# The second layer norm of the last attention moved from GpSimd to VectorE, in two-source operations

## The edit

The second norm is split otherwise between the engines. Behind the variance VectorE at once computes (sum less mean) times gain; when GpSimd's root is there, VectorE multiplies by it and adds the bias, into `X1`. GpSimd's two operations of this norm go. The buffer of the sum is single, that of the product with the gain double. The first norm's output is written as a two-source operation too, its second factor broadcast along the row.

```diff
@@ -1307,9 +1307,8 @@
         z_o1 = area(D)
         z_o = [area(D) for _ in range(2)]
         z_oT = [chunks(97) for _ in range(2)]
-        xs = [area(D) for _ in range(2)]
-        x2n = [area(D) for _ in range(2)]
-        x2g = area(D)
+        xs = area(D)
+        x2g = [area(D) for _ in range(2)]
         z_x2T = [chunks(97) for _ in range(2)]
         z_stats, z_mv2 = area(6), [area(2) for _ in range(2)]
         z_eps2, z_rstd2 = area(1), [area(1) for _ in range(2)]
@@ -1677,16 +1676,21 @@
 
                 n, i, t = rows_of(m), m % 2, tile_z(m)
                 v.wait_ge(z_op_done, m)
-                chain.link(v.tensor_tensor(xs[i][0:n], PS[0:n, 2, 0:D], X1[0:n, t], ALU.add))
-                chain.link(v.bn_stats(z_stats[0:n], xs[i][0:n]))
-                v.bn_aggr(z_mv2[i][0:n], z_stats[0:n]).then_inc(z_var2, 1)
+                wait(v, z_x2n, m - 1)
+                chain.link(v.tensor_tensor(xs[0:n], PS[0:n, 2, 0:D], X1[0:n, t], ALU.add))
+                chain.link(v.bn_stats(z_stats[0:n], xs[0:n]))
+                aggregated = v.bn_aggr(z_mv2[i][0:n], z_stats[0:n])
+                aggregated.then_inc(z_var2, 1)
+                v.wait_ge(z_var2, m)
+                v.scalar_tensor_tensor(x2g[i][0:n], xs[0:n], z_mv2[i][0:n, 0:1], ROW("ln1_g")[0:n], ALU.subtract, ALU.mult)\
+                    .then_inc(z_x2n, 1)
 
             def normed(m):
                 n, i = rows_of(m), m % 2
                 v.wait_ge(z_rstd2_ready, m)
-                wait(v, z_x2_ready, m - 2)
-                v.tensor_scalar(x2n[i][0:n], xs[i][0:n], z_mv2[i][0:n, 0:1], z_rstd2[i][0:n], ALU.subtract, ALU.mult)\
-                    .then_inc(z_x2n, 1)
+                v.wait_ge(z_x2n, m)
+                v.scalar_tensor_tensor(X1[0:n, tile_z(m)], x2g[i][0:n], z_rstd2[i][0:n], ROW("ln1_b")[0:n], ALU.mult, ALU.add)\
+                    .then_inc(z_x2_ready, 1)
 
             def logits(m):
                 n = rows_of(m)
@@ -1749,8 +1753,8 @@
                     layer_norm_stats(v, chain, HT[:, t], c_stats, c_mv[i], z_var)
                 elif stage == "norm":
                     v.wait_ge(z_rstd, u + 1)
-                    v.tensor_scalar(X1[:, t], HT[:, t], c_mv[i][:, 0:1], c_rstd[i], ALU.subtract, ALU.mult)\
-                        .then_inc(z_src, 1)
+                    v.scalar_tensor_tensor(X1[:, t], HT[:, t], c_mv[i][:, 0:1], c_rstd[i].broadcast_to([P, D]), ALU.subtract,
+                                           ALU.mult).then_inc(z_src, 1)
                 if u == 0:
                     continue
                 if u == ALL and stage in ("pT", "pv", "oT"):
@@ -1828,13 +1832,6 @@
                 chain.link(g.tensor_scalar(z_eps2[0:n], z_mv2[i][0:n, 1:2], EPS_LN, None, ALU.add))
                 g.tensor_tensor(z_rstd2[i][0:n], z_eps2[0:n], c_minus_half[0:n], ALU.pow).then_inc(z_rstd2_ready, 1)
 
-            def scaled(m):
-                n, i = rows_of(m), m % 2
-                g.wait_ge(z_x2n, m)
-                wait(g, z_x2_ready, m - 1)
-                chain.link(g.tensor_tensor(x2g[0:n], x2n[i][0:n], ROW("ln1_g")[0:n], ALU.mult))
-                g.tensor_tensor(X1[0:n, tile_z(m)], x2g[0:n], ROW("ln1_b")[0:n], ALU.add).then_inc(z_x2_ready, 1)
-
             g.wait_ge(set_up, 4)
             g.wait_ge(loaded["later"], 16 * 3)
             for stage, u in bodies(ORDER_Z, NZ):
@@ -1866,8 +1863,6 @@
                                     p_c[i].unsqueeze(2).broadcast_to([P, H, HD]), ALU.mult).then_inc(z_own_ready, 1)
                 elif stage == "oproj":
                     root2(u)
-                elif stage == "norm2":
-                    scaled(u)
 
 
 
```

## What the kernel has to compute

```python
def _L1_ffn_ref(src, ...):          # src: 32 images x 65 tokens x 192
    Q, K, V = ...                   # 12 heads of 16
    logits = einsum('bqhd,bkhd->bhqk', Q, K) * scale
    logits = gamma * _zscore_last(logits, T)
    attn = einsum('bhqk,bkhd->bqhd', softmax(logits), V).reshape(B, T, D)
    attn = attn @ Wo.T + bo
    x = (s - mean(s)) * rsqrt(var(s) + 1e-5) * ln1_g + ln1_b      # s = src + attn
    gate_scores = softmax(x @ Wg.T + bg)                          # routes x to experts
    ...
```

## Where the time went without the edit

| | |
|---|---|
| median of 3 runs | 1129.78 us (1126.61 to 1134.77) |
| profiled execution: time, span | 1135.57 us, 1133.8 us |
| mean granted TensorE clock | 0.795 of full |
| TensorE matmul / weight load busy | 76% / 60% |
| VectorE / ScalarE / GpSimd busy | 43% / 26% / 30% |

### One profiled run, no edit

How to read it: one execution, slowest core, us unless ns; L and a number is a source line. 1 busy time by engine, 2 the same in 40 slices (tenths; PEclk the granted TensorE clock), 3 DMA queues, 4 the chain that set the end, 5 groups by cost and what they waited for, 6 DMA issues and landing times.

```text
span 1133.8 us, 17717 instructions
## 1 busy us (share of the span) xinstructions
PE 858.1 (76%) x5418; PEld 683.6 (60%) x5419; DVE 483.5 (43%) x1489; ACT 298.0 (26%) x653; POOL 343.8 (30%) x520
## 2 busy tenths in 40 slices
PE   5887885079999598986998998896204999999600
PEld 4666663047788377764686777776202887788500
DVE  3664664201111479874566556664400111111155
ACT  1222221023232145442333333331000323232100
POOL 0443342500000444421445445442275000000174
PEclk9998997569999669886657668855555999999955
DMA  7436700111110423100000000000021111111033
GB/s 235 147 105 182 230 21 9 49 29 38 41 35 28 140 68 99 53 2 1 1 1 1 1 1 1 1 1 1 10 74 43 36 36 38 38 35 35 30 84 77
DMA packets 42594, 58.29 MB, mean 51 GB/s; under 512 B 5406, under 2 KB 34318, under 8 KB 42396
## 3 DMA queue, kind: packets, MB, share of 16 engines
q1 hardware_dynamic: 35196, 44.68, 13.4%
q0 software_dynamic: 4800, 9.59, 2.8%
q10 hardware_dynamic: 2528, 3.12, 1.0%
HBM read 36.07 MB, written 18.19 MB: 48 GB/s over the span
## 4 chain that ended last, share of the span: by engine, by line
PE 65%; DVE 11%; POOL 10%; issue 7%; ACT 3%; DMA 2%; ACTq 2%; SPq 0%; POOLq 0%; DVEq 0%
PE banks L829 15%; PE banks L847 10%; POOL tokens_by_expert L756 4%; PE banks L1378 4%; PE banks L838 4%; PE banks L357 3%; POOL scratch L1922 3%; PE banks L1462 3%; PE banks L368 3%; PE banks L1003 2%; PE banks L1405 2%; ACTq L498 2%; PE banks L1407 2%; PE banks L1488 2%; PE banks L1449 1%
## 5 line engine op out<-in xcount | busy, mean ns | idle before, releaser
L829 PE MATMUL banks<-w_sb,scratch 96*128 x480 | 174.8, 508 | 0.7 <-ACT scratch L859 0.4
L887 DVE TENSOR_TENSOR scratch<-banks,rows_sb 128x192 f32<-128x192 f32 x60 | 21.5, 358 | 261.3 <-PE banks L847 261.3
L847 PEld LDWEIGHTS banks<-w_sb,scratch 128*128 128x128 f32 x720 | 120.1, 190 | 17.8 <-issue 2.4
L847 PE MATMUL banks<-w_sb,scratch 128*128 x720 | 127.0, 326 | 1.6 <-DVE scratch L879 1.6
L829 PEld LDWEIGHTS banks<-w_sb,scratch 96*128 96x128 f32 x480 | 90.7, 199 | 53.9 <-issue 8.8
L1922 POOL DMA_INDIRECT scratch<-results_by_expert,slot_of x34 | 33.8, 996 | 213.5 <-DMA results_by_expert<-scratch 204.0
L821 PE MATMUL banks<-consts_sb,scratch 128*96 128x128 f32 x120 | 24.4, 287 | 80.2 <-DMA scratch<-tokens_by_expert 79.1
L864 ACT ACTIVATE scratch<-banks 128x768 f32<-128x768 f32 x60 | 48.7, 811 | 132.9 <-PE banks L829 132.9
L473 ACT ACTIVATE scratch<-banks 96x256 f32<-96x256 f32 (+3 forms) x117 | 42.0, 371 | 139.0 <-PE banks L363 71.7
L1558 ACT ACTIVATE scratch<-banks 96x256 f32<-96x256 f32 (+6 forms) x105 | 41.1, 396 | 135.9 <-PE banks L1364 47.2
L879 DVE COPY scratch<-banks 128x384 f32<-128x384 f32 x60 | 33.5, 558 | 99.2 <-PE banks L838 97.1
(11 more groups left out here) (257 smaller groups left out, 1616.0 us busy)
## 6 DMA issues: line engine op xcount, KB each, us to landing
w_sb<-in_w SPq DMA_DIRECT2D x24, 576.0 KB
scratch<-in_x_feat SPq DMA_DIRECT2D x16, 384.0 KB, 3.2
scratch<-tokens_by_expert SPq DMA_DIRECT2D x60, 96.0 KB, 1.9
results_by_expert<-scratch SPq DMA_DIRECT2D x60, 96.0 KB, 1.6
tokens_by_expert<-zero SPq DMA_DIRECT2D x4, 864.0 KB, 4.3
scratch<-scratch ACTq DMA_DIRECT2D x16, 168.0 KB, 2.4
tokens_by_expert<-zero SPq DMA_DIRECT2D x1, 2304.0 KB, 10.7
rows_sb<-in_rows SPq DMA_DIRECT2D x1, 1539.0 KB
```

Of the source, the lines that this page charges most:

```text
L829: mm = pe.matmul(PS[:, 2 + b, 0:HALF], XGT[k2][0:KC[c], c], W1[0:KC[c], c, bass.ds(e, 1), b * HALF:(b + 1) * HALF] .rearrange("p a f -> p ...
L847: mm = pe.matmul(PS[:, 6, 0:D], HIDT[k2][:, k], W2[:, bass.ds(e, 1), k].rearrange("p a d -> p (a d)"), start=k == 0, stop=k == FFK - 1)
```

## A guess before measuring

TensorE's two waits in the last attention were taken as the bound; 8 times (0.7 less 0.2) plus 1.2 us gave about 5 to 6 us off 1129.78, so 1124 us, range 1111 to 1134.

## On the chip

New time over old: 1.0047, so close to no change.

The changed kernel takes 1137.78 us (median of 20 runs, 1129.75 to 1142.64); beside it the kernel before took 1131.37 us (20 runs, 1126.28 to 1137.67). The ratio over all these runs, which is not the quotient of the two medians, is 1.0047, with a 95% interval of 1.0024 to 1.0070: about 5 us slower.

What follows compares the result with a forecast made beforehand.

Steps and rivals of the forecast that it cites:

- the saving that was forecast: Last attention: about 5 to 6 us off 1129.78, from an earlier VectorE copy in about 8 of 16 tiles and the end.
- The first half: VectorE's one-source last operation of the norm takes 1.53 us because GpSimd's operation over it keeps VectorE out.
- the copy that the replication of V awaits: VectorE's copy comes 0.7 to 0.8 us earlier: about 1.17 us saved, about 0.4 us added behind the variance.
- The delay of the multiplication: GpSimd's multiplication, with the exponent and next query matmuls, slips 0.1 to 0.4 us, say 0.2, counted 8 times.
- 0.27 us of slack: Before the change, GpSimd's multiplication began 0.27 us after VectorE's L1674 ended at 603.49.
- the 1.51 us ahead of the replication of V: TensorE's wait before L1405, seen in one tile of two looked at, so taken for about 8 of 16.
- The added operation: VectorE's extra operation behind the variance costs about 0.4 us.
- The last tile: Behind the last tile, where GpSimd's two operations have no slack, some 1.2 us go once.
- GpSimd's lighter load: GpSimd's two operations of about 0.52 us leave a place with slack, except behind the last tile.
- the way to the other side: If L1688's length doesn't depend on the kind of operation, nothing is won; 0.4 us on 17 tiles gives about 1137 us.

## Looking back

### Why the prediction was wrong

**The main cause.** The changed kernel is 0.47% slower because the new operation, the sum less mean times gain, stands on VectorE between the variance and the scores' scale, and nothing paid for it, as the saving that was forecast did not come. The operation delays GpSimd's multiplication of the scores from 0.93 to 1.29 us behind the variance, in 15 of 17 rounds. In about every second round TensorE waits for the key copy that follows the multiplication, 2.35 us where it was 1.97; in most of the others it waits, more briefly, for VectorE's copy of the transposed probabilities, which the same operation makes later. With that one operation added to the old kernel and nothing else, rounds at a like clock were 0.34 to 0.35 us longer (17.54 us instead of 17.20, 13.71 instead of 13.36) and the kernel took 1134.03 us beside 1130.92 (+0.38%, interval 0.06 to 0.71); with three such operations, +2.22%. One thing stays open: with the norm's last operation moved out of the way, moving the new one there too shortened a round at a clock of 0.50 from 17.57 to 17.19 us, but the kernel took 1118.31 us after 1118.99, and as both times leave room for 0 to 4 us, how much of a round's 0.38 us reaches the kernel's time is not shown.

**The step that failed.** The prediction took from the rows that VectorE is kept out by GpSimd, and that a two-source operation is not: such an operation of the same shape had run in 0.36 us, so 1.53 us would become about 0.36. The first half holds, the second does not. In 12 of 17 tiles the two-source operation took 1.65 to 1.73 us beside GpSimd's multiplication; in three it took 0.42 us, where it began 0.06 us ahead of the multiplication (which then took 1.71 us instead of 1.53), and in the last two GpSimd was idle. Once it was moved to another place it took 0.40 to 0.42 us in all 17 tiles. The 0.36 us in the old trace proved nothing, since GpSimd was idle just then: its row for the next step of the root ends with 4.82 us of idle time. The proof would have had to be a two-source operation under a large GpSimd operation such as that multiplication.

**What hung on it.** The forecast had the copy that the replication of V awaits 0.7 to 0.8 us earlier; in a usual round it came 0.49 us later (7.95 us behind the variance instead of 7.46), of which the added operation alone gave 0.36 us, and the idle time there went from 19.8 to 21.0 us instead of down. That this place was worth money was right: with the norm's last operation moved behind the copy the kernel took 1118.99 us, 1.0% below before, although the new operation still stood ahead of the scale.

**The terms that were mis-sized.** The delay of the multiplication was put at 0.1 to 0.4 us, say 0.2, and paid in 8 pairs of rounds. It is 0.36 us, and it was paid in rounds of either kind: one at a clock of 0.50 grew from 17.18 to 17.57 us, one at 0.56 to 0.57 from 17.20 to 17.57. The small figure came from 0.27 us of slack between the scale and the multiplication. But that slack was there because GpSimd's root ended later than the scale, and the new operation holds up the root as well (0.45 us for its first step instead of 0.23). The other factor, that the 1.51 us ahead of the replication of V is there in every second tile, was read off two tiles: in the profiled execution it was over 1 us in three rounds, about 0.55 in two, and under 0.25 in the other rounds that have it.

**What held.** The added operation takes 0.42 us, as estimated. The last tile did shed about 1.2 us: from the start of the norm's last VectorE operation to the copy of the gate's logits it took 2.70 us before and 1.54 us after (counted from the end of the variance it is 0.93 us, 3.67 and 2.74, as the root is held up there too). GpSimd's lighter load bought nothing that shows: a round at 0.56 takes 17.57 us in the changed kernel and 17.54 in the old kernel with the operation added, which keeps GpSimd's two operations. And the way to the other side that the prediction named, that the length of the norm's step on VectorE doesn't depend on the kind of operation, with 1137 us, is what happened: 1137.78 us. That it is so close is in part luck, as its sum counted 0.4 us in 17 tiles, left out the last tile's gain, and started from 1129.78 us where the kernel before later had 1131.37. From the measured terms, an estimate, 15 times 0.36 less 0.93 is 4.5 us, inside the measured 2.7 to 7.9.

### What to carry to other kernels

A VectorE operation that is long because it lies under a large GpSimd operation was not shortened here by giving it two sources; moving it out from under that operation did it (1118.99 us against 1137.78). Before trusting a row as the price of an operation, see what the neighbouring engine did in those microseconds. And work added on an engine is cheap only if nothing that this engine does next is awaited: here 0.42 us ahead of a tiny scale of 12 columns cost 0.36 us a round.

### What the runs showed of the hardware

VectorE's last operation of the norm took 1.65 us when it began just behind GpSimd's multiplication of 780 columns, and 0.42 us ahead of it; GpSimd's multiplication took 1.71 instead of 1.53 us then. Beside GpSimd's power on 12 columns the same VectorE operation took 0.41 to 0.42 us. And a GpSimd operation on a single column took 0.45 instead of 0.23 us when it began 0.05 us behind a VectorE operation with two sources.

TensorE's granted clock differs from round to round of one execution: 0.50 (its 1.2 GHz level) through a whole round of 17.18 us, 0.84 in the next. In the kernel with the norm's last operation moved, two rounds ran at 1.00 (the 2.4 GHz level) throughout (one did in the changed kernel), although TensorE was idle for 2.6 us of the one shown:

```profile
665.97:678.44 12.47, 9.87 (x106) 7.93 (x106) 8.90 (x29) 5.50 (x13) 6.57 (x9) 1.00 0.01 1
```

So an edit that opens or closes gaps can come with another pattern of clocks, and one profiled execution can mislead by several us: that of the kernel before took 1135.57 us, above its median of 1131.37. The changed kernel's 20 runs show how far the two go together: 1129.75 us at a mean clock of 0.806, 1142.64 us at 0.793. The kernel with the moved operation had 0.808 to 0.816 in its seven runs, and its profiled one, at 0.808, was the slowest (1124.78 us). That this higher clock is why its gain (19 us against the changed kernel) is above what was expected is likely, but it was not tested.
